# Weight pieces issued by ScalarE into four staging tiles, and the clears of padded buffers dealt to three engines

**Trace summary.** One profiled execution on the slowest core, in us unless ns is written; L12 is line 12 of the kernel. 1 busy time (PEld: TensorE's weight loads), 2 busy tenths in 40 slices (PEclk: granted clock), 3 DMA queues, 4 the chain that ended last, 5 costly groups with the idle time before them and its releaser, 6 DMA issues.

```text
span 432.9 us, 12192 instructions; the slowest of 8 cores (429.8 to 432.9 us)
## 1 busy us (share of the span) xinstructions
PE 394.6 (91%) x4854; PEld 339.0 (78%) x4854; DVE 335.6 (78%) x834; ACT 240.3 (56%) x489; POOL 216.2 (50%) x234
## 2 busy tenths in 40 slices
PE   5378978969999999999999999899999999988997
PEld 5156767857888878897899878787898788866886
DVE  4568799999769997899888888658966985676533
ACT  4336656864587557673776277454775534452331
POOL 5637467341676525673555444673156433301663
PEclk9789999999999999999999999999999999999999
DMA  7657265631342323131253003432310221002201
GB/s 189 148 118 201 63 178 161 152 79 39 113 118 67 86 64 112 27 88 35 66 181 92 14 27 98 100 95 69 116 46 2 63 101 38 1 28 98 99 2 48
DMA packets 43608, 37.03 MB, mean 86 GB/s; under 512 B 5408, under 2 KB 40608, under 8 KB 42528
## 3 DMA queue, kind: packets, MB, share of 16 engines
q1 hardware_dynamic: 43552, 36.26, 29.4%
HBM read 21.38 MB, written 2.16 MB: 54 GB/s over the span
## 4 chain that ended last, share of the span: by engine, by line
PE 65%; DVE 20%; DMA 5%; ACT 3%; POOL 3%; issue 3%; SPq 1%; DVEq 0%; ACTq 0%; POOLq 0%
PE gate_up_bank L1293 18%; PE down_bank L1293 10%; PE score_bank L1470 9%; PE setup_bank L1293 8%; PE out_bank L1498 6%; DVE top_score L1191 5%; PE out_bank L1293 4%; PE score_bank L1293 3%; PE out_bank L1506 2%; DMA coef_rows<-coef_scratch_ffn 2%; DVE rotary_parts L1115 2%; PE out_bank L1513 1%; PE setup_bank L1302 1%; DMA coef_rows<-in_wide 1%; DVE wide_lo L1007 1%
## 5 line engine op out<-in xcount | busy, mean ns | idle before, releaser
L1191 DVE TENSOR_REDUCE top_score<-score_bank 128x4 bf16<-128x512 f32 x126 | 84.2, 684 | 15.1 <-PE score_bank L1470 14.5
L962 ACT ACTIVATE probs<-score_bank 128x512 f32<-128x512 f32 x102 | 60.2, 597 | 36.3 <-PE score_bank L1470 34.4
L1293 PE MATMUL gate_up_bank<-xT_hi_ffn,wide_hi 128*128 128x256 f16 x280 | 76.4, 273 | 0.4 <-DVE gated L1246 0.4
L1293 PE MATMUL gate_up_bank<-xT_hi_ffn,wide_lo 128*128 128x256 f16 x280 | 76.3, 272 | 0.0
L1293 PE MATMUL gate_up_bank<-xT_lo_ffn,wide_hi 128*128 128x256 f16 x280 | 76.2, 272 | 0.0
L845 POOL TENSOR_TENSOR hidden_lo<-hidden,hidden_hi 128x512 f16<-128x512 f32 x35 | 40.5, 1158 | 69.4 <-ACT hidden_hi L1000 69.4
L812 POOL TENSOR_SCALAR_AFFINE_SELECT probs<-probs 128x512 f32<-128x512 f32 x64 | 41.3, 657 | 27.5 <-ACT probs L962 27.4
L839 POOL TENSOR_TENSOR hidden<-hidden,coef_rows 128x512 f32<-128x512 f32 x28 | 35.7, 1275 | 31.5 <-DVE hidden L1253 25.2
L823 POOL TENSOR_TENSOR rotary_parts<-rotary_parts 128x512 f32<-128x512 f32 x16 | 20.4, 1272 | 34.6 <-DVE rotary_parts L1115 34.6
L943 ACT CAST score_bank<-causal_bf 128x512 f32<-128x512 bf16 x48 | 28.1, 594 | 9.5 <-DVE top_score L1191 9.1
L968 ACT COPY outT<-out_bank 128x512 f32<-128x512 f32 x32 | 18.5, 584 | 24.3 <-PE out_bank L1498 24.1
(11 more groups left out here) (300 smaller groups left out, 1166.2 us busy)
## 6 DMA issues: line engine op xcount, KB each, us to landing
coef_rows<-coef_scratch_ffn SPq DMA_DIRECT2D x7, 1024.0 KB, 5.9
x_in<-in_x SPq DMA_DIRECT2D x8, 256.0 KB, 3.7
ctxT_in<-in_ctxT SPq DMA_DIRECT2D x16, 128.0 KB, 2.8
x_again<-in_x SPq DMA_DIRECT2D x8, 256.0 KB, 3.7
q_packed_selfo<-self_qk_hi SPq DMA_DIRECT2D x64, 32.0 KB
k_packed_selfo<-self_qk_hi SPq DMA_DIRECT2D x32, 64.0 KB, 2.4
k_packed_crosso<-cross_qk_hi SPq DMA_DIRECT2D x32, 64.0 KB, 2.7
q_packed_crosso<-cross_qk_hi SPq DMA_DIRECT2D x32, 64.0 KB, 2.4
```

Of the source, the lines that this page charges most:

```text
L962: nc.scalar.activation(probs[s][:, g * HG:(g + 1) * HG, :], bank[:, :].rearrange("p (h q) -> p h q", h=HG), ACT.Exp, scale=SCORE_SCALE).th ...
L1191: nc.vector.reduce_max(top_score[s][:, heads:heads + HG], bank[:, :].rearrange("p (h k) -> p h k", h=HG), AX_X).then_inc(maxed[z][s].sem, 1)
L1293: last = mm(dst, a, b, start=(n == 1 and not opened), stop=(closes and n == 3 * len(pairs)), skip_group_check=True)
```

**Starting point.**

- median of 3 runs: 436.94 us (436.06 to 437.33)
- profiled execution's own time: 434.69 us
- its span, slowest core (core 3): 432.9 us
- all cores: 429.8 to 432.9 us, granted clock 0.984 to 0.992
- PE, PEld busy: 91%, 78%
- DVE, ACT, POOL busy: 78%, 56%, 50%

**Computes.**

```python
x = x + self_attention(layernorm(x))          # 16 heads of 16, latent keys and values of 64, rotary, causal
x = x + cross_attention(layernorm(x), ctx)    # 16 heads, projections with biases b1..b4
x = x + experts(layernorm(x))                 # 8 experts, top 2 by softmax router, and a shared one
```

**Change tried.** Pieces 4 to 14 of the weights are no longer loaded by SyncE but issued by ScalarE on its own queue. They take turns in four tiles instead of two (two more are borrowed from the later rows of `coef_rows` and from `hidden`), and ScalarE issues pieces 4 and 5 right after the high half of piece 2, then each further piece three ahead of the one whose high half it has just written. The eight clears, all GpSimd's before, are dealt out: VectorE clears the first self-attention query and value buffers at its start, ScalarE copies the second query buffer from the first, and GpSimd keeps five. The orders of VectorE's and TensorE's steps are unchanged; SyncE's and ScalarE's strings move the W letters, and GpSimd's loses three Z.

```diff
-STAGED = 4
+FIRST_TILES, TURNING_TILES = 2, 4
+STAGED = FIRST_TILES + TURNING_TILES
+AHEAD = 4
 def staged(n):
-    return (n, 1) if n < 2 else (2 + n % 2, n // 2)
+    if n < FIRST_TILES:
+        return n, 1
+    turn, tile = divmod(n - FIRST_TILES, TURNING_TILES)
+    return FIRST_TILES + tile, turn + 1
...
+PADS = {VECTOR: [(SELF_OUT, 0, "queries"), (SELF_OUT, 0, "values")],
+        SCALAR: [(SELF_OUT, 1, "queries")],
+        POOL: [(CROSS_OUT, 0, "queries"), (CROSS_OUT, 0, "values"), (SELF_OUT, 1, "values"),
+               (CROSS_OUT, 1, "queries"), (CROSS_OUT, 1, "values")]}
...
     for n in range(len(CHUNKS)):
-        steps += [(WEIGHTS, "load_weights", n)] if n >= STAGED else []
-        steps += [(WEIGHTS, "weight_hi", n), (WEIGHTS, "weight_lo", n)]
+        steps += [(WEIGHTS, "weight_hi", n)]
+        if n == FIRST_TILES:
+            steps += [(WEIGHTS, "load_weights", ahead) for ahead in range(AHEAD, STAGED)]
+        if STAGED <= n + TURNING_TILES - 1 < len(CHUNKS):
+            steps += [(WEIGHTS, "load_weights", n + TURNING_TILES - 1)]
+        steps += [(WEIGHTS, "weight_lo", n)]
...
     POOL: (
-        "ZZIZIIZZIKIZIIIIIVUVKUUIVVUIIZIIIZXU...
+        "ZZIIIIKIZIIIIIVUVKUUIVVUIIZIIIZXU...
     SCALAR: (
-        "WWWIZWIKWIIIKWIWIWUVIKVUUVVUIKVWU...
+        "WWWWWIZWIKWWIIIKWWIWWIWWUVIKVUUVVUIKVWWU...
...
+            def load_chunk(n):          # now in ScalarE's program
+                if n >= STAGED:
+                    act.wait_ge(chunk_lo, n - TURNING_TILES + 1)
+                src, _, _ = chunk(n)
+                tile, _ = staged(n)
+                act.dma_start(staging[tile][:, 0:src.shape[1]], src).then_inc(chunk_loaded[tile], 16)
+            act.wait_ge(padded[VECTOR], 1)
+            nc.scalar.copy(q_packed[SELF_OUT][1][0:K_ROWS, :, :, :].bitcast(F32),
+                           q_packed[SELF_OUT][0][0:K_ROWS, :, :, :].bitcast(F32)).then_inc(padded[SCALAR], 1)
...
+            nc.vector.memset(q_packed[SELF_OUT][0][0:K_ROWS, :, :, :].bitcast(F32), 0.0).then_inc(padded[VECTOR], 1)
+            nc.vector.memset(values[SELF_OUT][0][:, :, :, :], 1.0).then_inc(padded[VECTOR], 1)
```

More of the change, by code:

```diff
@@ L167, in cross_query_chain, with pad_of @@
                                              "norm_lo", "queries", "queries_hi", "queries_lo", "pack_queries")]
-PADS = [(z, half, what) for half in range(2) for z in (SELF_OUT, CROSS_OUT) for what in ("queries", "values")]
-def pads_until(z, half, what):
-    return 1 + PADS.index((z, half, what))
+SYNC, POOL, SCALAR, VECTOR, TENSOR = "sync", "gpsimd", "scalar", "vector", "tensor"
+PADS = {VECTOR: [(SELF_OUT, 0, "queries"), (SELF_OUT, 0, "values")],
+        SCALAR: [(SELF_OUT, 1, "queries")],
+        POOL: [(CROSS_OUT, 0, "queries"), (CROSS_OUT, 0, "values"), (SELF_OUT, 1, "values"),
+               (CROSS_OUT, 1, "queries"), (CROSS_OUT, 1, "values")]}
+def pad_of(z, half, what):
+    engine = next(e for e, pads in PADS.items() if (z, half, what) in pads)
+    return engine, 1 + PADS[engine].index((z, half, what))
 def padding_chain():
-    return ([(PADDING, "constants", 0)] + [(PADDING, "pad", n) for n in range(len(PADS))]
+    return ([(PADDING, "constants", 0)] + [(PADDING, "pad", n) for n in range(len(PADS[POOL]))]
             + [(PADDING, "unit", 0)])
@@ L213, in blocks_of @@
     return {"F": range(NBLOCKS - 1), "G": range(NBLOCKS - 1, NBLOCKS)}.get(letter, range(NBLOCKS))
-SYNC, POOL, SCALAR, VECTOR, TENSOR = "sync", "gpsimd", "scalar", "vector", "tensor"
 DONE_BY = {
-    SYNC: ("load_x", "load_context", "load_residual", "load_weights", "pack_queries", "pack_keys", "unit", "top_pack",
+    SYNC: ("load_x", "load_context", "load_residual", "pack_queries", "pack_keys", "unit", "top_pack",
            "coef_spread", "store"),
     POOL: ("pad", "rstd", "add_b4", "context_lo", "mask", "latent_rstd", "rotary_add", "rotary_lo", "scale", "split_lo"),
-    SCALAR: ("weight_hi", "constants", "norm_hi", "rotary_hi", "latent_hi", "values_copy", "context_hi",
+    SCALAR: ("load_weights", "weight_hi", "constants", "norm_hi", "rotary_hi", "latent_hi", "values_copy", "context_hi",
              "keys_hi", "queries_hi",
@@ L239 @@
     SYNC: (
-        "WUIWIWIWKKWIWIIZKWWIIUXWWKIIWIKSXSTFDCKIIKIITXSKSFDICFITXKSSFCDKIFSIIITXKSDFCFKIKTXSSIKCFFDSTXSCKFDF"
-        "XCDFFGFGG"),
+        "UIIIKKIIIZKIIUXKIIIKSXSTFDCKIIKIITXSKSFDICFITXKSSFCDKIFSIIITXKSDFCFKIKTXSSIKCFFDSTXSCKFDFXCDFFGFGG"),
     POOL: (
-        "ZZIZIIZZIKIZIIIIIVUVKUUIVVUIIZIIIZXUIIIUUVVUVIVIIXKXIIFFXITTTTKFSSFSSIIFIFIFIXFIXFFTTTTFSSSSIIFIFIFX"
-        "XFFIIFKTFFTFTTFSSSSIIFIIXFFIKIFFXTFFTTTFFISFSSSIFIXIXFFKFFFIFTTFFTTFSSSSFXFFFXFFFKTFFTTTSSFSSFXXFFFF"
-        "FFFFFFGFFGFFFGGFGGFGFG"),
+        "ZZIIIIKIZIIIIIVUVKUUIVVUIIZIIIZXUIIIUUVVUVIVIIXKXIIFFXITTTTKFSSFSSIIFIFIFIXFIXFFTTTTFSSSSIIFIFIFXXFF"
+        "IIFKTFFTFTTFSSSSIIFIIXFFIKIFFXTFFTTTFFISFSSSIFIXIXFFKFFFIFTTFFTTFSSSSFXFFFXFFFKTFFTTTSSFSSFXXFFFFFFF"
+        "FFFGFFGFFFGGFGGFGFG"),
     SCALAR: (
[L247 to L251, removed]
+        "WWWWWIZWIKWWIIIKWWIWWIWWUVIKVUUVVUIKVWWUIWWVIUIIVUUXWWIIWWXVUIKUVUVAUIVBAWWBVAIBWABTBSASTWBIAISXTXST"
+        "FFKFSTKFFFDTTTCTSIDSTFSDFSTDDSTICITFCFSCTIDCSTISFFXCTXSCDTFSTKTTSTFICSTDSSFFDSKDFSDFFDCTICSITCCFFCDS"
+        "IITTSXFTSFXTCTSTDFFTKSFTIKCSDFSSDSTFFDSDCDFFTICSFTICCTSCDIISFFTXXSCFTSFTDKTTFFSTTFIDCSTSSDSDFDDSFFCI"
+        "TICFSFDTCKFCSICTITFFSSXCFFTXSTDFTFSTTFKTCSFSSSFFTDTSCFFCSFTCCTSTCSXFFTXDCSDFDSDFDKTSFTFTDTFKCSSTSSFC"
+        "SCTFFCDCSFDFFCXXDCFFDDFFDFDCFCFCDCCDDCDDFCDFFDFFGFGGGFFGGFFGFGFGGFGGG"),
     VECTOR: (
@@ L495, in decoder_layer @@
         probs_flat = probs[0][:, :, :].rearrange("p h q -> p (h q)")
-        staging = [probs_flat[:, 0:CHUNK], probs_flat[:, CHUNK:2 * CHUNK],
-                   x2_halves[:, :, :, :].rearrange("p h s d -> p (h s d)"),
-                   coef_rows[:, 0:4, :].rearrange("p r t -> p (r t)")]
         setup_bank = bank("setup_bank")
@@ L531, in decoder_layer @@
         constants_filled = sem("constants_filled")
-        padding_ready = sem("padding_ready")
+        padded = {engine: sem(f"padded_by_{engine}") for engine in PADS}
         units_ready = sem("units_ready")
@@ L594, in decoder_layer @@
         experts = {z: Experts(z) for z in FFNS}
+        staging = [probs_flat[:, 0:CHUNK], probs_flat[:, CHUNK:2 * CHUNK],
+                   x2_halves[:, :, :, :].rearrange("p h s d -> p (h s d)"),
+                   coef_rows[:, 0:4, :].rearrange("p r t -> p (r t)"),
+                   coef_rows[:, 4:8, :].rearrange("p r t -> p (r t)"),
+                   experts[FFN].hidden[:, :, :].rearrange("p m t -> p (m t)")]
         def ffn_block(z, b):
@@ L655, in pack @@
                 if b < 2:
-                    sp.wait_ge(padding_ready, pads_until(z, b, "queries"))
+                    engine, pads = pad_of(z, b, "queries")
+                    sp.wait_ge(padded[engine], pads)
+                    if (z, b) == (SELF_OUT, 0):
+                        sp.wait_ge(padded[SCALAR], 1)
                 if b >= 2:
@@ L684, in load_chunk @@
                 if n >= STAGED:
-                    sp.wait_ge(chunk_lo, n - 1)
+                    sp.wait_ge(chunk_lo, n - TURNING_TILES + 1)
                 src, _, _ = chunk(n)
@@ L695, in _ @@
             load_ctx(0)
-            for n in range(FIRST_CHUNKS, STAGED):
+            for n in range(FIRST_CHUNKS, AHEAD):
                 load_chunk(n)
@@ L700, in _ @@
                 f, fb = experts.get(z), ffn_block(z, b)
-                if kind == "load_weights":
-                    load_chunk(n)
                 if kind == "load_x":
@@ L782, in pad @@
                 if what == "queries":
-                    nc.gpsimd.memset(q_packed[z][half][0:K_ROWS, :, :, :].bitcast(F32), 0.0).then_inc(padding_ready, 1)
+                    nc.gpsimd.memset(q_packed[z][half][0:K_ROWS, :, :, :].bitcast(F32), 0.0).then_inc(padded[POOL], 1)
                 else:
-                    nc.gpsimd.memset(values[z][half][:, :, :, :], 1.0).then_inc(padding_ready, 1)
+                    nc.gpsimd.memset(values[z][half][:, :, :, :], 1.0).then_inc(padded[POOL], 1)
             for z, kind, n, b in steps_of(POOL):
@@ L789, in _ @@
                 if kind == "pad":
-                    pad(*PADS[n])
+                    pad(*PADS[POOL][n])
                 if kind == "rstd":
@@ L854, in split_high @@
                 nc.scalar.mul(hi, staging[tile][:, 0:src.shape[1]], WS).then_inc(chunk_hi, 1)
+            def load_chunk(n):
[7 more added lines that the diff above has]
+                           q_packed[SELF_OUT][0][0:K_ROWS, :, :, :].bitcast(F32)).then_inc(padded[SCALAR], 1)
             for z, kind, n, b in steps_of(SCALAR):
                 f, fb = experts.get(z), ffn_block(z, b)
+                if kind == "load_weights":
+                    load_chunk(n)
                 if kind == "weight_hi":
@@ L890, in _ @@
                     if b < 2:
-                        act.wait_ge(padding_ready, pads_until(SELF_OUT, b, "values"))
```

(7 more changed lines are left out.)

**Outcome.** Slower: a run takes 0.71% more time than it did.

The changed kernel took 439.3 us (439.08 to 440.07) where the kernel before took 436.94 us on the same chip: a ratio of 1.0071, with a 95% interval of 1.0041 to 1.0102. It is slower by 0.7%, where 434.9 us was forecast. The profiled execution took 440.07 us.

The account below looks back on a forecast made before the run. The chain of one block, not a full engine, was taken to bound the opening, its gain carried to the end as a shift. Gains 1.0 + 1.0 + 0.5 less 0.6, about 2 us, gave 434.9 us, between 432.0 and 437.6.

Parts of the forecast that it names:

- Issued earlier from its own queue, the weight load leaves the chain: In the opening, a 4.79 us weight load ScalarE idled for leaves the chain when issued earlier from ScalarE's queue: 1.0 us gained.
- SyncE sends the first keys about 0.5 us earlier: In the opening, SyncE, freed of weight loads between its packing transfers, sends the first keys about 0.5 us earlier.
- The issues ahead of the high half of x, 0.6 us: Early on ScalarE, two load issues at an estimated 0.4 us each delay the high half of x by about 0.6 us.
- The latent low half, 1.0 us of gain: In the opening, VectorE's low half of the latent values falls from 1.47 to 0.4-0.5 us with three clears off GpSimd.
- The way to the other side, 439.3 us: First 90 us: eleven ScalarE issues cost 4.4 us, VectorE's clears outlast x's arrival, less 2 us gains; slower by over 0.3%: 0.17.

**Why the prediction was wrong.**

The main cause: weight pieces 7 and 8, 388 KB each, went out on ScalarE's queue at 25 to 29 us, in the middle of the key transfers of the first block, and shared the 16 DMA engines with them. The first scores began 4.32 us after the last key transfer's issue instead of 1.86 (mean of 8 cores), and everything behind them moved back. Two loads of the same pieces that nothing waits for, added at those two places to the unchanged kernel, made it 3.4 us slower (438.22 against 434.82 us, ratio 1.0097) with the same gap, 4.29 us. With four pieces issued at other times in the changed kernel, the gap was 1.86 us again, and the time 1.0029 of before instead of 1.0071.

Point by point:

- **"Issued earlier from its own queue, the weight load leaves the chain" (1.0 us of gain): the step that failed.** The load did leave: in the profiled core the chain had 4.79 us of it before and none after. But the step asked only who waits for the piece and not what travels beside it; the sum had no term for that. SyncE's one queue had kept an order: on the profiled core of the kernel before, piece 6 went out at 23.87 us, ahead of the keys, and piece 7 at 30.10, behind them. On three cores piece 7 was issued at 28.5 to 29.0 us, right behind the last key transfer, and the scores still came 1.8 us after it. On its own queue a piece is held back by no key. Nor could ScalarE use piece 7 earlier: on the profiled core its high half ran at 34.86 us, as before (34.91), behind a high half of the next block that GpSimd released only then. This first crossing of weights and keys was worth 2.3 us in the mean core. Measured by the start of ScalarE's latent activation, the changed kernel fell behind the kernel before by another 1.23 us between blocks 0 and 1; with pieces 7 and 8 issued 7 to 8 us earlier it caught up 1.10 us there.
- The same happened in the second block, where pieces 10 and 11 met its keys near 50 us: with 7 and 8 alone moved away, a step of 1.07 us remained there and the keys took a median of 4.4 us from issue to landing (slowest core); with 10 and 11 moved too, the step was 0.19 us and the keys took 2.5. That is another 0.9 us, which the prediction did not have.
- **"SyncE sends the first keys about 0.5 us earlier": true of the issue in the mean core, false of what counts.** The first key transfer went out 0.36 us earlier in the mean core (24.44 us before, 24.08 after) and 0.96 us later on the profiled one. The last key transfer's issue ended at 28.93 us before and at 28.49 after, 0.44 us earlier in the mean core, but the first scores came at 32.81 instead of 30.79 us.
- **The issues ahead of the high half of x, 0.6 us: right in size, but short of a term.** They took 0.38 and 0.65 us in the profiled core. With the loads moved and the clears left on GpSimd, the high half of x started 0.62 us later than before in the mean core (9.66 us for 9.04). What the sum lacked is the clock: on the profiled core PE then ran the twelve products of the first projection at 1.2 GHz, 2.7 us for 1.5. With the two issues moved behind the high half of x all eight cores of the profiled execution took 1.5 us, the mean core was no longer late in block 0 (-0.14 us for +0.75), and about 1 us came back at its end (434.9 to 433.9 us). The kernel took 438.27 us for 439.3, at a ratio to its own neighbour of 1.0074 for 1.0071; how much the metric gained is not settled.
- **The latent low half, 1.0 us of gain: right in the row, nothing in the time by itself.** It fell from 1.47 to 0.42 us once GpSimd's work no longer stood beside it. The Trainium skill's page "SBUF — State Buffer", section "Who interferes with whom", says that a VectorE instruction with two SBUF inputs contends with a GpSimd instruction that reads SBUF; this row agrees. The dealt clears alone, put into the kernel before, brought the mean core 0.6 us forward in the opening and the kernel nothing that can be measured (435.19 us, ratio 1.0006, mean span of a core 431.3 us with and without). Beside the moved loads they were worth more: with the clears back on GpSimd the changed kernel took 441.1 us instead of 439.3.
- **The way to the other side, 439.3 us, had the measured number and a wrong mechanism.** It had eleven issues and VectorE's clears in ScalarE's and VectorE's way. The issues took 0.33 to 0.65 us each in the profiled core (up to 1.78 us for the second one in another core), but only the two ahead of x were seen to cost time, about 1 us; the clears cost nothing. That the figures agree is an accident.

The mean core's account, by how late the latent activation of block 3 starts: 2.3 us and 0.9 us for the two crossings and about 1.1 us for the two issues make 4.3; 3.08 us was measured, which is 0.7% of 437 us, so 1.2 us came back elsewhere. The dealt clears are 0.9 of that (4.02 us without them, 3.08 with them). On the profiled core the wait for the keys also cost clock: PE stood idle for 3.16 us, the granted clock of 30 to 40 us was 0.83 instead of 1.00, and groups of four score products took 0.43 us at 1.2 GHz instead of 0.24 at 2.4. How much of the 0.7% is the clock was not separated from the wait.

The Trainium skill's page "DMA: Bandwidth & Descriptors" says in "Issuing engines are not separate DMA queues" that transfers started by different engines run on the same 16 DMA engines and interleave, and that a second issuer saves only issue time. The two extra loads agree with the sharing: the keys' median from issue to landing was 4.6 us on the slowest core of that kernel, and 3.4 on that of the kernel before. The same page's "Queues, rings and completion order" has each DMA engine take turns between queues packet by packet; no run here shows the single packets.

What stays open: with all four pieces moved the kernel is still 0.3% above before (1.0005 to 1.0052). It keeps the two issues ahead of x, and on its slowest core the twelve products still took 2.7 us, so they may be the rest; the two moves were not tried together. Nor was queue separated from moment: the loads were moved in time on ScalarE's queue, and no run puts a piece among the keys on SyncE's own queue.

**What to carry to other kernels.**

Before a bulk load is given a queue of its own or issued further ahead, list the small transfers that someone waits for at that time: the order within one queue may be what protects them (argued here, not shown). Look for stretches of the timeline with the DMA engines busy and a compute engine idle for "issue", and test the suspicion by adding a load that nobody waits for to the old kernel. Issue far ahead only into stretches in which nothing urgent is moving, and only as far ahead as the consumer needs.

**What was not expected of the hardware.**

- 776 KB put in flight on another queue moved the landing of 64 KB transfers from a median of 2.9 to 4.5 us (mean of 8 cores) and the scores behind them by 2.4 us.
- Two DMA issues on ScalarE, 1.03 us together, went with a larger loss in clock on the slowest core than their own delay: its first projection took 2.7 us at 1.2 GHz instead of 1.5 at 2.4, after PE had been idle for 2.23 us instead of 1.49. Another core, idle for 2.91 us there, ran it at 2.4 GHz, so the idle time just before does not tell by itself which core is hit.
- A gain in the opening can be gone at the end: the clears alone moved the mean core 0.6 us forward at 80 us, and its span over all executions was 431.3 us as before.
